# Clears of the routed regions moved behind load 8, and the side work of attention block 10 moved later in its block

### Which function is being tuned?

```python
x = hidden_states                       # (2, 1024, 128)
x = x + 0.5 * ffn(layernorm(x))
x = x + attention(layernorm(x))         # 16 heads of 8, windows of 3 x 32 keys
x = x + 0.5 * ffn(layernorm(x))

def ffn(x):                             # 8 experts, the best 2 of each token, and one shared
    shared = silu(x @ shared_w1.T) @ shared_w2.T
    gates = scatter(softmax(top_2(x @ gate_w.T)))
    h = einsum('td,ehd->teh', x, experts_w1)
    y = einsum('teh,edh->ted', silu(h), experts_w2)
    return shared + einsum('ted,te->td', y, gates)
```

### What was edited?

All eight clears are issued in one run directly before load 9, in both FFNs, instead of three before load 6, three before load 7 and two before load 8. In block 10 the second half of batch 0's rows is turned behind the block's first turn of probabilities instead of before it, ScalarE copies it behind the block's exponentials, and the logits come behind the block's last turn.

```diff
-            CLEAR_AHEAD_OF = {6: range(0, 3), 7: range(3, 6), 8: range(6, NEXP)}
+            CLEAR_AHEAD_OF = {FULL: range(NEXP)}
...
 # ScalarE, first_side and second_side
-                if blk in (9, 10):
-                    copy_half(R1B0, 0, blk - 9, SIDE_ATTN)
+                if blk == 9:
+                    copy_half(R1B0, 0, 0, SIDE_ATTN)
...
+                if blk == 10:
+                    copy_half(R1B0, 0, 1, SIDE_ATTN)
...
 # TensorE, first_side
-                if blk == 10:
-                    pe.wait_ge(half_copied, 2 * R1B0 + 1)
-                    turn_half(R1B0, 0, 1, SIDE_ATTN)
...
 # TensorE, second_side
                 if blk == 10:
-                    pe.wait_ge(half_copied, 2 * R1B0 + 2)
-                    logits(R1B0, 0, SIDE_ATTN)
+                    pe.wait_ge(half_copied, 2 * R1B0 + 1)
+                    turn_half(R1B0, 0, 1, SIDE_ATTN)
...
 # TensorE, attn_block
                 turn_prob(blk, 1)
                 turn_prob(blk, 2)
+                if blk == 10:
+                    pe.wait_ge(half_copied, 2 * R1B0 + 2)
+                    logits(R1B0, 0, SIDE_ATTN)
```

### What did one profiled run look like?

One profiled execution on the slowest core, in us unless ns is written; L12 is line 12 of the kernel. 1 busy time (PEld: TensorE's weight loads), 2 busy tenths in 40 slices (PEclk: granted clock), 3 DMA queues, 4 the chain that ended last, 5 costly groups with the idle time before them and its releaser, 6 DMA issues.

```text
span 393.1 us, 14213 instructions
## 1 busy us (share of the span) xinstructions
PE 351.4 (89%) x4927; PEld 325.9 (83%) x4927; DVE 269.9 (69%) x841; ACT 205.4 (52%) x502; POOL 168.5 (43%) x183
## 2 busy tenths in 40 slices
PE   7989998999999777979999999879858899999992
PEld 7889997999998665868778887779748899999992
DVE  4988785566678664996757288876945756667573
ACT  1232365566664446768678377734514556654330
POOL 4657674000276156853094004867440000671374
PEclk9699999999999979999999579998969999999997
DMA  8981233222343126300220121112133122342233
GB/s 248 417 161 52 67 97 106 85 62 79 77 116 88 47 55 152 75 23 3 47 49 13 24 55 40 37 50 83 48 89 97 58 62 76 107 116 62 55 80 88
DMA packets 43533, 32.92 MB, mean 84 GB/s; under 512 B 5392, under 2 KB 40784, under 8 KB 43216
## 3 DMA queue, kind: packets, MB, share of 16 engines
q1 hardware_dynamic: 39088, 23.25, 20.7%
q0 software_dynamic: 4096, 8.40, 7.8%
q10 hardware_dynamic: 288, 0.44, 0.4%
HBM read 15.77 MB, written 11.86 MB: 70 GB/s over the span
## 4 chain that ended last, share of the span: by engine, by line
PE 56%; DVE 12%; issue 10%; POOL 9%; SPq 4%; DMA 4%; ACT 4%; POOLq 0%; DVEq 0%
PE ps L723 16%; PE ps L707 15%; POOL got L411 7%; PE ps L799 7%; PE ps L778 6%; PE ps L753 4%; PE ps L639 2%; ACT prob L537 2%; SPq L315 2%; PE ps L690 2%; SPq L316 2%; DVE act L1325 1%; DVE prob_t L1386 1%; DMA expert_out<-yall 1%; DMA x<-x_in 1%
## 5 line engine op out<-in xcount | busy, mean ns | idle before, releaser
L723 PE MATMUL ps<-w,act 128*128 (+1 forms) x880 | 122.7, 284 | 5.4 <-issue 3.4
L511 ACT ACTIVATE th<-ps 128x512 f32<-128x512 f32 x110 | 65.6, 596 | 103.4 <-PE ps L707 103.3
L723 PEld LDWEIGHTS ps<-w,act 128*128 128x128 f32 x880 | 109.8, 196 | 10.4 <-issue 6.2
L411 POOL DMA_INDIRECT got<-expert_out,out_slot_i x64 | 61.0, 953 | 120.9 <-DMA expert_out<-yall 101.7
L1325 DVE SCALAR_TENSOR_TENSOR act<-th,ps 128x512 f32<-128x512 f32 x110 | 75.4, 686 | 29.8 <-ACT th L511 28.3
L707 PE MATMUL ps<-xt,w1u 128*128 128x128 f32 x624 | 84.0, 278 | 3.1 <-issue 3.0
L397 POOL DMA_INDIRECT expert_rows<-xn,slot_i x64 | 62.5, 976 | 50.8 <-DVE slot_i L1081 33.0
L707 PEld LDWEIGHTS ps<-xt,w1u 128*128 128x128 f32 x624 | 76.9, 194 | 4.8 <-issue 4.6
L537 ACT ACTIVATE prob<-ps,nmx 128x96 f32<-128x96 f32 x256 | 62.1, 380 | 28.4 <-DVE nmx L1378 28.4
L503 ACT ACTIVATE w1u<-w 128x512 f32 x78 | 49.1, 630 | 19.5 <-issue 15.1
L778 PE MATMUL ps<-cst,prob 128*128 128x128 f32 x256 | 41.8, 297 | 6.7 <-DVE prob_t L1386 4.3
(11 more groups left out here) (109 smaller groups left out, 317.6 us busy)
## 6 DMA issues: line engine op xcount, KB each, us to landing
xrow<-expert_rows SPq DMA_DIRECT2D x78, 64.0 KB, 1.9
expert_out<-yall SPq DMA_DIRECT2D x16, 256.0 KB, 2.3
vwin<-vsb SPq DMA_DIRECT2D x44, 72.0 KB
w<-w1t SPq DMA_DIRECT2D x1, 2048.0 KB, 11.1
w<-w2t SPq DMA_DIRECT2D x1, 2048.0 KB, 14.6
expert_rows<-xn,slot_i POOLq DMA_INDIRECT x64, 2.2
expert_rows<-zero SPq DMA_DIRECT2D x16, 64.0 KB
got<-expert_out,out_slot_i POOLq DMA_INDIRECT x64, 2.6
```

Source lines behind the costliest of these rows:

```text
L411: pool.indirect_dma_start(out=got[:, k, t, :], out_offset=None, in_=yrows[0:(ROUTED if b else FIRST) * P, :], in_offset=bass.IndirectOffse ...
L511: s.activation(th[:, k, :], ps[:, H_BANK + k, :], ACT.Tanh, scale=0.5).then_inc(th_ready, 1)
L723: last = pe.matmul(ps[:, Y_BANK + i % 2, 0:D], act[:, i % 2, c * P:(c + 1) * P], w, start=(c == 0), stop=(c == KCH - 1))
```

### How fast was the old version?

| what | value |
|---|---|
| median of three runs | 402.05 us |
| the profiled execution | 395.0 us, its span 393.1 us |
| TensorE matmuls, busy | 351.4 us, 89% |
| VectorE, busy | 269.9 us, 69% |
| ScalarE, busy | 205.4 us, 52% |
| GpSimd, busy | 168.5 us, 43% |
| mean granted TensorE clock | 0.946 |
| chain that ended last: PE, DVE, issue, POOL | 56%, 12%, 10%, 9% |

### Did it help?

New time over old: 1.0226, so slower.

| | before | after |
|---|---|---|
| median | 400.1 us (4 runs, 395.63 to 402.71) | 404.72 us (4 runs, 401.7 to 406.0) |
| ratio, 95% interval | | 1.0226 (1.0169 to 1.0282) |
| span of the profiled execution | 393.1 us | 403.4 us |
| TensorE busy | 351.4 us | 355.6 us |
| mean granted clock | 0.946 | 0.926 |

The change is slower by 2.3%, about 9 us; the interval, 1.7 to 2.8%, leaves open whether it is more than 2%. The chip runs the same kernel in a faster and in a slower state: the medians, of all runs, lie only 4.6 us apart, and the ratio compares the fast runs alone. The two profiled executions lie 10.3 us apart and show where. Each row is a piece of the span between two events on TensorE: the first turn of a routed tile (L690 before, L692 after) and the first product of attention block 0.

The account below looks back on a forecast made before the run. The prediction took TensorE to bound the kernel around both parts of the change, as long as the tiles of rows arrive. Its terms, 8 - 1.5 - 2.4 = about +4 us, gave 406.0 us, range 400.5 to 411.0.

Parts of the forecast that it names:

- The first FFN, foreseen as +8 us: First FFN: eight clears behind tile 3's store make load 9's tile 6.5 us late, plus half clock of 1.5 to 2 us.
- the direct delay: First FFN: load 9 goes out at about 76.0, its tile is turned near 78 instead of 71.53, 6.5 us late.
- no slack behind it: First FFN: TensorE has no later slack in the stage to make up the 6.5 us.
- The half clock behind the stop: First FFN: a stop of that length brings the half clock behind it, worth another 1.5 to 2 us.
- The last FFN, foreseen as -1.5 us: Last FFN: load 9 goes out near 295.4 instead of 296.97; the early stop moves behind tile 8, -1.5 us.
- Block 10, foreseen as -2.4 us: Attention block 10: -1 us for waits that go, -1.4 us for the chance that the half clock goes.
- One microsecond of it: Block 10: TensorE's 0.75 us wait for the normalised rows and a similar ScalarE latency go, -1 us.
- The other 1.4: Blocks 10 and 11: half clock from 218 on costs about 4 us; one chance in three it is gone, -1.4 us.
- The sum: Whole kernel: first FFN, last FFN and block 10 together, 8 - 1.5 - 2.4 = about +4 us.
- A difference over 2%: Whole kernel: slower by over 2% was given a chance of 0.15, within 2% 0.83, faster by over 2% 0.02.

### Why the time came out where it did

**The main cause.** The change puts all eight clears of the first FFN between the store of tiles 0 to 3 and load 9, and the list of places for them is shared by both FFNs. With these clears alone moved, the kernel took 406.73 us against 397.58 beside it (ratio 1.0238); with them alone put back, 395.05 us (ratio 0.9966). SyncE first waits until 63.66 us for the result that it is to store, then takes 8.03 us for eight clears, waits for the last to land, and issues load 9 at 75.35 us instead of 68.55. TensorE stands still for 7.45 us, and then works until about 84 us at half clock.

**The first FFN, foreseen as +8 us, was 9.6 us in the trace.** Load 9 was counted to go out at about 76.0 and tile 9 to be turned near 78; it was 75.35 and 77.20. The clears began a microsecond later than counted (65.24 against 64.3), followed each other every 1.10 us, not 1.25, and load 9 went out 2.1 us behind them, not 2.5. So the direct delay is 5.7 us, not 6.5, and that TensorE has no slack behind it, as foreseen, held: the delay is still whole at the end of the stage. The half clock behind the stop was put at 1.5 to 2 us, after the one in the last FFN before, and cost more than 3 us: from the turn of tile 9 to that of tile 12 it took 9.4 us instead of 5.8. That term was mis-sized. The half clock lasted nearly seven microseconds beyond the return of work at 77.2; behind the 4.27 us stop at tile 6 of the last FFN before, which ended at 288, it lasted less than five. The trace has the clock at 0.50 from 74 to 82. The Trainium skill, "TensorE: Matmul & The Clock Gate", section "HAM oscillation — how this bites in real kernels", tells of the same pattern: a wait for data lets the clock fall, and the next tile starts at the low one. The trace agrees.

**The last FFN, foreseen as -1.5 us, was no gain.** Load 9 did go out 1.65 us earlier, counted from tile 0 (25.36 against 27.01 us), and tile 9 was turned 1.9 us earlier. But the sum left out that the half clock would move along with the stop, to a place where it counts in full. Before, it lay behind the stop at tile 6, where TensorE had to wait for tile 7's rows anyhow; now, from tile 9 to tile 38 it took 61.5 us instead of 59.2. In all this stage and the end behind it took 0.5 us more. The last FFN's clears alone moved gave a ratio of 1.0047 (1.0008 to 1.0086). This is a step that failed: the half clock was charged to the first FFN's stop, and not to this one.

**Block 10, foreseen as -2.4 us, was worth nothing.** One microsecond of it was the wait of TensorE for the normalised rows, 0.75 us, and a similar latency of ScalarE. That wait went. The other 1.4 was one chance in three that about 4 us of half clock in blocks 10 and 11 go (a third of 4 is 1.3). In the trace of the change the block took 8.0 us, at full clock, instead of 11.3. But in two kernels with block 10 in the old order, one with only the first FFN's clears moved and one with only the last FFN's, the block took 8.65 and 8.64 us, at full clock too and with the same 0.75 us wait. So the new order itself was worth 0.6 us, and the half clock seen at block 10 was not a property of that block. The step that failed is to take it for one, and to book its going as a gain at the end: with block 10 alone changed, the clock was at 0.50 from 248 to 260 us, where it had been whole, the attention took 131.7 us against 131.9, and the ratio was 1.0062 (1.0012 to 1.0113). What decides where the half clock falls in the attention, where TensorE is busy for most of the time, these runs don't show.

**The sum was too small, though the time was met.** The parts were summed to +4 us, from 402.05; the measured difference is 2.3%, about 9 us. In the traces +8 became +9.6, -1.5 became +0.5 and -2.4 became +0.1. That the median of 404.72 lies near the 406.0 that was foreseen is luck: three runs had put the kernel before at 402.05 us, while the larger sets give 400.1 and 397.6. A difference over 2% was thought to have a chance of 0.15.

**What stays open.** The three parts measured alone, 1.0238, 1.0047 and 1.0062, multiply to 1.035, above the 1.0226 of the whole, and the change without the first FFN's part gave 0.9966, below the two small parts taken together. The intervals are wide enough for the first, not for the second. In the profiled executions the attention took from 131.7 to 134.6 us in kernels that differ nowhere in its instructions but in block 10; with the last FFN's clears alone moved, its instructions are all as before, and it took 134.3 us instead of 131.9. That is as large as what is left over. It may come from where the half clock falls, but no run varied that alone. Why the kernel with block 10 alone changed is 0.6% slower by the times stays open as well: its trace is of its fastest execution and shows no loss.

### What carries over to other kernels?

A short transfer that no one waits for is not free on a queue that also issues the loads: eight clears of 64 KB cost SyncE 8.0 us of issue, and placed together in front of one awaited load they become one stop, where spread in twos and threes among loads they hid for the most part in the first FFN. Before putting work behind an entry of such a list, see what stands in front of it in program order (here a store that waited 3.7 us) and which other stage reads the same table. Count the half clock behind every stop that is made or moved; and where a half clock is seen in the middle of a busy stage, look at other kernels with the same code there before tying it to that code, and book a gain only if the stage's end comes earlier too.

### What did the runs show of the hardware?

- Clears whose address is loaded from SBUF follow each other on SyncE every 1.10 us in the first FFN after the change, and every 1.19 us on average in the last (eight in 8.03 and 8.68 us); the issue itself is 0.34 us of that, the two pieces of the value load 0.28 and 0.16 us. The transfer of 64 KB doesn't pace them: the last one took 1.55 us from issue to landing, longer than the step from one to the next.
- Behind the stop of 7.45 us the granted clock was 0.50 from 74 to 82 and whole again by 86, though TensorE had work from 77.2 on; behind the one of 3.33 us, in the kernel with four clears in front of load 9, it was low only between 74 and 78.
- In attention the half clock lasts while TensorE is all but fully busy (4.00 of 4.00 us in each window from 248 to 260 in the kernel with block 10 alone changed, behind a wait of 1.8 us). The same wait of 0.75 us in block 10 was followed at once by the half clock in the kernel before, but left the clock whole for at least 4 us in the two kernels with one FFN's clears alone moved.
